# Two orders changed in a fused attention and feed-forward kernel: the output projection's place in its step, and the copy of the attention sums on ScalarE

## The chip, the cores and the metric

The kernel runs on one core of a Trainium2 chip. The metric is the device time of one execution in microseconds (us); each time below is a median of several runs, or that of one profiled execution where the text says so. The engines are named as in the profile: PE is TensorE (its matmuls), PEld its weight loads, DVE is VectorE, ACT is ScalarE, POOL is GpSimd, SP is SyncE, which here only issues DMAs.

## The reference

The input x is 4 sequences of 1024 tokens of 256 channels. The reference normalises each token and adds an attention block and a feed-forward block that both read the normalised tokens:

```python
xn = _layernorm(x, axis=-1)
x = x + attn(xn, wq, bq, wk, bk, wv, bv, wo, bo) + ffn(xn, W1, W2, W3)
```

Attention has 16 query heads of 16 channels and 2 groups of keys and values, each shared by 8 heads. Queries and keys are turned by rotary embeddings, the scores of all 1024 keys go through a softmax, and the result goes through `wo`:

```python
scores = jnp.einsum('bqhd,bkhd->bhqk', q, k_exp) * hd ** (-0.5)
attn = jax.nn.softmax(scores, axis=-1)
out = jnp.einsum('bhqk,bkhd->bqhd', attn, v_exp).reshape(b, s, d)
return out @ wo + bo
```

The feed-forward block is `W2 . fwht(silu(W1 x) * (W3 x))` with 1024 hidden channels.

## The kernel before

The first 356 us or so compute layer norm, projections and the whole feed-forward block, and write queries and keys (split into fp16 parts) to memory. The rest is attention, and the change touches only that.

**How attention is cut.** There are 8 iterations, one for each pair of a key group and a sequence. An iteration has two quads of four heads, each quad two halves of 512 queries, each half 8 tiles of 128 keys: 2 x 2 x 8 = 32 steps, numbered j. In a step PE computes the transposed scores of one key tile for four heads (`scores`, L1082), ACT takes their exponentials (L687) into one of two buffers `prob`, and one step later PE multiplies them by the values (`sums`, L1099). A column of ones in the values gives the softmax's denominators as well.

**The sums' bank.** The sums of the 8 key tiles of a half accumulate in a single PSUM bank, number 7. `save_sums` (L675, ACT) copies this bank to `osum` in SBUF when the eighth tile is in. The first sums of the next half overwrite the bank, so in `sums` PE waits on `osum_done` for that copy (L1094). The copies fall at j = 1, 9, 17 and 25, before that step's four exponentials; they serve the sums of step j-2, and the sums behind them are those of step j-1, issued in step j.

**The maxima, or first pass.** The exponentials need each query's maximum, which is found 12 steps (LEAD) ahead: for each of 32 units of a quad PE computes plain scores of 128 queries against 512 keys for two heads (an S1 entry, L1052), and DVE reduces them (L889). After every 16 units DVE joins the halves (`mleast`, L897), POOL scales and splits the result, DVE transposes it (an MT entry, L906), and SP carries it by two DMAs into the rows that `scores` reads.

**The ring.** S1 entries and the output projection (WO entries) share four PSUM banks in two slots of two banks. Entry n may be filled by PE once DVE has freed entry n-2 (`ring_free`). A WO entry is four fp32 matmuls of 128x128 with `wo` (L1058), and DVE adds its 128x1024 result to y (L910). Before WO, the sums must be normalised: DVE takes reciprocals of the denominators (an RC entry, L876), SP spreads them by DMA, and POOL multiplies (an NM entry, L568).

**The order of the work.** It is written out by hand. `ring_entries` lists each step's entries, and `ring_schedule` places them in the six places (GAPS) of a step: an entry goes behind the first scores (place 0) until the step's second S1 has come, and from then on behind the third scores (place 3). PE runs place 0: scores of head 0; 1: head 1; 2: half of the sums; 3: head 2; 4: head 3; 5: the other half of the sums. PE, DVE and POOL all walk through the same schedule, each doing its own part of an entry. S1 entries come two a step; an RC comes at j = 4, 12, 20, 28; an MT in the same four steps; WO entries come at j = 4 (first half of the queries) and j = 12 (second half), in iterations 1 to 7, and twice more in the tail. This makes 14 WO entries in the loop and 31 copies ahead of further sums.

The lines that decide on PE about a ring entry and about the sums are:

```python
pe.wait_ge(ring_free, n - 1)                   # fill, every entry
pe.wait_ge(norm_done, 2 * (i - 1) + a + 1)     # fill, WO only
pe.wait_ge(osum_done, 4 * i + s // ST)         # sums, first key tile of a half
pe.wait_ge(exp_done, QUAD * ITSTEPS * i + QUAD * (s + 1))
```

Of the kernel before, what the change touches and what calls it, by code (L numbers as in the profile page):

```python
# [23 lines left out]
ST = S // P  # L24
# [16 lines left out]
NORM_AT = (2, 10)  # L41
# [21 lines left out]
def turned_at(g):  # L63

    return [g // (STEPS // QB) - 1] if g % (STEPS // QB) == TURN_AT and g >= STEPS // QB else []


def ring_entries(j, first, last):
    g = j + LEAD
    out = []  # L70
    for half, step in enumerate(NORM_AT):
        if not first and j == step + 2:
            out += [("WO", half, 0)]
    if not (last and g // STEPS > 1):
        out += [("S1", g // STEPS, 2 * (g % STEPS)), ("S1", g // STEPS, 2 * (g % STEPS) + 1)]
    out += [("MT", m, 0) for m in turned_at(g) if not (last and m >= 2 * QB)]
    if j == 2:
        out.append(("CV", 1, 0))
    if j % ST == RECIP_AT and not (first and j == RECIP_AT):
        out.append(("RC", (j // ST - 1) % 4, 0))  # L80
    if j == STEPS + 2 and not last:
        out.append(("CV", 0, 0))
    for half, step in enumerate(NORM_AT):
        if not first and j == step:
            out += [("NM", half, 0)]
    return out


# [16 lines left out]
def ring_schedule(first, last):  # L105

    out = [[] for _ in range(GAPS * ITSTEPS)]
    for j in range(ITSTEPS):  # L110
        units = 0
        for entry in ring_entries(j, first, last):
            if entry[0] == "S1":
                units += 1
            out[GAPS * j + UNIT_AT[max(units, 1) - 1]].append(entry)
    return out
# [47 lines left out]
def build(nc, x, wqkv, bqkv, wo, bo, w1t, w3t, w2t, cos_t, sin_t, nsin_t, ident_in, had_in, out):  # L164
# [6 lines left out]
    with ExitStack() as ctx:  # L171
# [423 lines left out]
        def _(act):  # L595
# [69 lines left out]
            def save_sums(i, s):  # L665

                if s == -1:
                    i, s = i - 1, ITSTEPS - 1
                k = (s + 1) // ST
                act.wait_ge(pv_done, QB * (ITSTEPS * i + s + 1))  # L670
                if not (isinstance(i, int) and i == 0 and k == 1):

                    act.wait_ge(dens_in, 16 * (4 * i + k - 1))
                    act.wait_ge(sums_in[k % 2], 16 * QUAD * (2 * i + k // 2))
                nc.scalar.copy(osum[:, :], ps[:, 7, :]).then_inc(osum_done, 1)  # L675

            def iteration(i, first, last):
                for j in range(ITSTEPS):
                    for h in range(QUAD):
                        if h == 0 and j % ST == 1 and not (first and j == 1):  # L680
                            save_sums(i, j - 2)
                        u = QUAD * j + h
                        act.wait_ge(s2_done, QUAD * ITSTEPS * i + u + 1)
                        if h == 0 and not (first and j < 2):

                            act.wait_ge(pv_done, QB * (ITSTEPS * i + j - 1))
                        nc.scalar.activation(prob[j % 2][:, h, :], ps[:, 4 + u % 3, :], ACT.Exp,  # L687
                                             scale=scale_reg).then_inc(exp_done, 1)

            iteration(0, True, False)  # L690
            for i in range(1, NIT - 1):
                iteration(i, False, False)
            iteration(NIT - 1, False, True)
            save_sums(NIT - 1, ITSTEPS - 1)

# [475 lines left out]
```

## Time and profile before

| | us |
|---|---|
| median of 3 runs | 1053.12 (1052.73 to 1053.26) |
| profiled execution, its own time | 1052.73 |
| its span, first to last instruction | 1050.9 |
| PE busy in the span | 970.7 (92%) |
| DVE busy | 859.1 (82%) |
| ACT busy | 672.5 (64%) |
| POOL busy | 91.5 (9%) |

The span and the time of the profiled execution differ by what lies before the first and after the last instruction. The shares are means over the span, in which the feed-forward part and the attention part are very unlike. Matmuls are pipelined and their ends are modelled, so a PE shown as busy need not be at its limit; starts of instructions are the safer thing to read.

### The profile page before, as it was taken

How to read it: one execution, taken by the hardware profiler on the slowest of the kernel's cores; microseconds unless marked ns; L12 is line 12 of the kernel's file. 1: busy time of each engine (PE TensorE's matmuls, PEld its weight loads, DVE VectorE, ACT ScalarE, POOL GpSimd, SP SyncE). 2: the span in 40 equal slices, each digit the busy share in tenths (PEclk: the TensorE clock that was granted, in tenths of full speed). 3: DMA queues.
4: the chain of work that ended last, by engine and by line, in shares of the span. 5: the costliest groups of instructions: out<-in, count | busy, mean ns of one | idle time of the engine just before them, and what ended most of it. 6: DMA issues, size and time to landing. Idle time of an engine off the chain costs nothing.

```text
span 1050.9 us, 20422 instructions
## 1 busy us (share of the span) xinstructions
PE 970.7 (92%) x8180; PEld 463.1 (44%) x8180; DVE 859.1 (82%) x1156; ACT 672.5 (64%) x1244; POOL 91.5 (9%) x157
## 2 busy tenths in 40 slices
PE   3789999999999949999999999999999999999993
PEld 2578878879879802222222222222222222222222
DVE  4967586684685499999999999999999999999921
ACT  3132232241231308998898898898898898898891
POOL 4411010010110000001001000000000000000000
PEclk9899999999999958999999999999999999999996
DMA  6010110110100211112112112112121221221101
GB/s 182 21 51 1 51 51 1 51 50 2 51 22 11 74 30 43 37 44 58 34 44 59 35 44 59 32 49 54 30 55 48 72 59 42 76 61 37 59 22 51
DMA packets 52240, 48.60 MB, mean 46 GB/s; under 512 B 21168, under 2 KB 37808, under 8 KB 52144
## 3 DMA queue, kind: packets, MB, share of 16 engines
q1 hardware_dynamic: 47280, 45.46, 15.3%
q10 hardware_dynamic: 4864, 1.84, 0.7%
q8 instruction: 64, 1.05, 0.4%
q14 instruction: 32, 0.26, 0.1%
HBM read 31.78 MB, written 11.01 MB: 41 GB/s over the span
## 4 chain that ended last, share of the span: by engine, by line
PE 72%; DVE 16%; ACT 6%; issue 3%; ACTq 1%; DMA 1%; SPq 0%; POOLq 0%; DVEq 0%
PE ps L1099 26%; PE ps L950 17%; PE ps L1082 16%; PE ps L1052 9%; DVE hid_p L793 4%; PE ps L1058 3%; ACT work L687 3%; DVE work L787 3%; DVE negmax L889 3%; ACT osum L675 2%; ACT work L634 1%; DVE stats L702 1%; DVE work L740 1%; ACTq L600 1%; DVE xn L714 1%
## 5 line engine op out<-in xcount | busy, mean ns | idle before, releaser
L687 ACT ACTIVATE work<-ps 128x512 f32<-128x512 f32 x1024 | 558.8, 597 | 101.8 <-PE ps L1082 85.7
L889 DVE TENSOR_REDUCE negmax<-ps 128x2 f32<-128x1024 f32 x512 | 585.1, 1207 | 3.3 <-PE ps L1052 2.4
L1099 PE MATMUL ps<-work,v 128*32 128x256 f32 x4096 | 328.3, 392 | 10.9 <-ACT osum L675 9.9
L1082 PE MATMUL ps<-q,k 50*128 50x512 f16 x1024 | 325.9, 384 | 0.0
L1052 PE MATMUL ps<-k,w2h 48*128 48x512 f16 x1024 | 288.5, 393 | 13.8 <-DVE negmax L889 13.1
L950 PE MATMUL ps<-xnt_p,w_p 128*128 128x512 f32 x768 | 190.3, 401 | 10.9 <-DVE w_p L858 7.0
L634 ACT ACTIVATE work<-ps 128x512 f32<-128x512 f32 x64 | 38.3, 598 | 226.8 <-PE ps L950 139.1
L1099 PEld LDWEIGHTS ps<-work,v 128*32 128x32 f32 x4096 | 81.2, 108 | 226.2 <-issue 128.3
L1082 PEld LDWEIGHTS ps<-q,k 50*128 50x128 f16 x1024 | 69.8, 94 | 214.4 <-ACT work L687 191.1
L950 PEld LDWEIGHTS ps<-xnt_p,w_p 128*128 128x128 f32 x768 | 142.8, 190 | 43.1 <-DVE w_p L858 7.3
L950 PE MATMUL ps<-w2t_p,hid_p 128*128 128x256 f32 x768 | 89.7, 278 | 2.7 <-DVE hid_p L793 2.0
L950 PEld LDWEIGHTS ps<-w2t_p,hid_p 128*128 128x128 f32 x768 | 88.1, 188 | 4.7 <-DVE hid_p L793 4.7
L1052 PEld LDWEIGHTS ps<-k,w2h 48*128 48x128 f16 x1024 | 50.8, 94 | 40.7 <-DVE negmax L889 32.3
L840 DVE TENSOR_TENSOR y<-y,ps 128x256 f32<-128x256 f32 x32 | 13.5, 421 | 65.8 <-PE ps L950 65.8
L787 DVE TENSOR_TENSOR work<-work,ps 128x512 f32<-128x512 f32 x64 | 43.8, 684 | 22.4 <-PE ps L950 16.5
L793 DVE TENSOR_TENSOR hid_p<-work,hid_p 128x512 fp32r<-128x512 f32 x64 | 58.3, 910 | 0.7
L910 DVE TENSOR_TENSOR y<-y,ps 128x1024 f32<-128x1024 f32 x16 | 19.5, 1221 | 43.5 <-PE ps L1058 43.5
L554 POOL TENSOR_TENSOR mscaled<-mleast,mdown 128x16 f32<-128x16 f32 x32 | 6.9, 216 | 491.3 <-DVE mleast L897 491.3
L620 ACT CAST hid_p<-work 128x512 fp32r<-128x512 f32 x64 | 39.2, 612 | 8.2 <-DVE work L787 8.2
L1058 PE MATMUL ps<-wo_sb,x_in 128*128 128x256 f32 x128 | 33.7, 408 | 11.1 <-POOL x_in L568 11.1
L568 POOL TENSOR_TENSOR x_in<-x_in,xn 128x512 f32<-128x512 f32 x16 | 20.3, 1271 | 195.3 <-DMA xn<-recip_rows 195.3
L1058 PEld LDWEIGHTS ps<-wo_sb,x_in 128*128 128x128 f32 x128 | 24.1, 198 | 18.0 <-issue 15.1
(72 smaller groups left out, 409.8 us busy)
## 6 DMA issues: line engine op xcount, KB each, us to landing
qk_parts<-qkp SPq DMA_DIRECT2D x16, 384.0 KB, 2.9
w2h<-qk_parts SPq DMA_DIRECT2D x96, 64.0 KB, 2.8
k<-qk_parts SPq DMA_DIRECT2D x192, 32.0 KB, 1.9
q<-qk_parts SPq DMA_DIRECT2D x96, 64.0 KB, 2.3
x_in<-in_x SPq DMA_DIRECT2D x8, 512.0 KB, 3.2
x_in<-osum SPq DMA_DIRECT2D x128, 32.0 KB, 1.9
xn<-recip_rows SPq DMA_DIRECT2D x32, 128.0 KB
out<-y SPq DMA_DIRECT2D x3, 1024.0 KB, 6.0
```

The source lines that it names most:

```text
L620: nc.scalar.copy(hid_p[0][:, c, :], sg[c % 2][:, :]).then_inc(hid_hi, 1)
L634: nc.scalar.activation(sg[c % 2][:, :], ps[:, c % 2, :], ACT.Silu).then_inc(silu_done, 1)
L675: nc.scalar.copy(osum[:, :], ps[:, 7, :]).then_inc(osum_done, 1)
L687: nc.scalar.activation(prob[j % 2][:, h, :], ps[:, 4 + u % 3, :], ACT.Exp, scale=scale_reg).then_inc(exp_done, 1)
L787: nc.vector.tensor_tensor(sg[c % 2][:, :], sg[c % 2][:, :], ps[:, 2 + c % 2, :], ALU.mult).then_inc(hid_done, 1)
L793: nc.vector.tensor_tensor(hid_p[1][:, c, :], sg[c % 2][:, :], hid_p[0][:, c, :].bitcast(F32), ALU.subtract).then_inc(hid_lo, 1)
L889: nc.vector.tensor_reduce(negmax[m % 2][:, half, :, j, t % (ST // QB)], two, AX.X, ALU.max, negate=True).then_inc(ring_free, 1)
L950: m = pe.matmul(out, left[a], right[b], start=(first and n == 0), stop=(last and n == 2))
L1052: m = pe.matmul(two[:, e, :], q1[p][rows, j, t * P:(t + 1) * P], k1[p][rows, half * 512:(half + 1) * 512], start=True, stop=True)
L1058: m = pe.matmul(two[:, t // 2, (t % 2) * D:(t % 2 + 1) * D], attnt[:, a, t * P:(t + 1) * P], wo_sb[:, ds(g, 1), :].rearrange("p a n -> p ( ...
L1082: pe.matmul(ps[:, 4 + u % 3, :], k2[p][rows, kt * P:(kt + 1) * P], q2[p][rows, h // 2, half * 512:(half + 1) * 512], start=True, stop=True ...
L1099: m = pe.matmul(ps[VW * h:VW * (h + 1), 7, cols], v2[p][:, kt, :], prob[s % 2][:, h, cols], start=(kt == 0 and c == 0), stop=(kt == ST - 1 ...
```

## The change

Two orders are changed, and no instruction is added or removed. In the steps that have a WO entry (j = 4 and j = 12), it is now listed last instead of first. By the rule of places it moves from place 0, ahead of the step's first S1, to place 3, behind the step's second S1; on DVE it also comes behind that step's MT and RC. And ACT now makes the copy `save_sums` behind the first of the four exponentials of its step instead of ahead of it.

```diff
 def ring_entries(j, first, last):
     g = j + LEAD
     out = []
-    for half, step in enumerate(NORM_AT):
-        if not first and j == step + 2:
-            out += [("WO", half, 0)]
     if not (last and g // STEPS > 1):
         out += [("S1", g // STEPS, 2 * (g % STEPS)), ("S1", g // STEPS, 2 * (g % STEPS) + 1)]
     out += [("MT", m, 0) for m in turned_at(g) if not (last and m >= 2 * QB)]
@@
     for half, step in enumerate(NORM_AT):
         if not first and j == step:
             out += [("NM", half, 0)]
+        if not first and j == step + 2:
+            out += [("WO", half, 0)]
     return out
@@
             def iteration(i, first, last):
                 for j in range(ITSTEPS):
                     for h in range(QUAD):
-                        if h == 0 and j % ST == 1 and not (first and j == 1):
+                        if h == 1 and j % ST == 1 and not (first and j == 1):
                             save_sums(i, j - 2)
```

## Rows read from the trace of the kernel before

**Rows 1.** Busy time by engine in one 80 us stretch, then granted clock.

```profile
560.00:640.00 80.00, 78.76 (x790) 22.02 (x788) 77.25 (x81) 71.56 (x133) 5.14 (x14) 1.00 0.18 47
```

**Rows 2.** Costliest groups, two of WO: busy, mean ns, idle before, releaser.

```profile
L910 DVE TENSOR_TENSOR y<-y,ps 128x1024 f32<-128x1024 f32 x16 | 19.5, 1221 | 43.5 <-PE ps L1058 43.5
...
L1058 PEld LDWEIGHTS ps<-wo_sb,x_in 128*128 128x128 f32 x128 | 24.1, 198 | 18.0 <-issue 15.1
```

**Rows 3.** Who waited for the copy, L675 (us, times).

```profile
  PE ps L1099: 9.9, 31
```

**Rows 4.** The chain that ended last: start, length, what (sums behind two copies).

```profile
597.24 0.64 PE ps L1099 x8
615.97 0.64 PE ps L1099 x8
```

**Rows 5.** Timeline of PE's matmuls, 617 to 636 us: start, length.

```profile
617.65 0.39 PE L1082 MATMUL ps<-q,k 50*128 50x512 f16 x1
...
618.19 0.64 PE L1099 MATMUL ps<-work,v 128*32 128x256 f32 x8
...
623.76 0.64 PE L1099 MATMUL ps<-work,v 128*32 128x256 f32 x8
...
635.38 0.60 PE L1052 MATMUL ps<-k,w2h 48*128 48x512 f16 x2
```

**Rows 6.** Timeline of ACT around the copy at j = 9.

```profile
574.95 0.59 ACT L687 ACTIVATE work<-ps 128x512 f32<-128x512 f32 x1
575.42 0.59 ACT L675 COPY osum<-ps 128x512 f32<-128x512 f32 x1
```

**Rows 7.** Timeline of PE around the same copy.

```profile
575.16 0.39 PE L1082 MATMUL ps<-q,k 50*128 50x512 f16 x1
...
576.07 0.64 PE L1099 MATMUL ps<-work,v 128*32 128x256 f32 x8 [0.28 <-ACT osum L675]
```

**Rows 8.** Timeline of all engines around the WO entry at j = 4.

```profile
561.40 1.99 PE L1058 MATMUL ps<-wo_sb,x_in 128*128 128x256 f32 x8
...
562.10 0.17 DVE L897 TENSOR_TENSOR mleast<-negmax 128x16 f32<-128x16 f32 x1
...
563.33 0.39 PE L1052 MATMUL ps<-k,w2h 48*128 48x512 f16 x2
...
563.44 1.22 DVE L910 TENSOR_TENSOR y<-y,ps 128x1024 f32<-128x1024 f32 x1 [1.17 <-PE ps L1058]
563.56 0.38 PE L1082 MATMUL ps<-q,k 50*128 50x512 f16 x1
...
563.98 0.60 ACT L687 ACTIVATE work<-ps 128x512 f32<-128x512 f32 x1 [1.87 <-PE ps L1082]
...
566.84 0.20 DVE L906 STREAM_TRANSPOSE mturned<-mparts 128x32 f16<-128x32 f16 x1
...
567.19 5.67 DVE L889 TENSOR_REDUCE negmax<-ps 128x2 f32<-128x1024 f32 x5
...
568.40 0.10 PEld L1052 LDWEIGHTS ps<-k,w2h 48*128 48x128 f16 x2 [0.22 <-DVE negmax L889]
```

**Rows 9.** Timeline of DVE, narrow windows within 568 to 642 us.

```profile
568.27 1.20 DVE L889 TENSOR_REDUCE negmax<-ps 128x2 f32<-128x1024 f32 x1
...
583.08 0.17 DVE L897 TENSOR_TENSOR mleast<-negmax 128x16 f32<-128x16 f32 x1
...
588.31 13.64 DVE L889 TENSOR_REDUCE negmax<-ps 128x2 f32<-128x1024 f32 x12
...
604.38 0.18 DVE L897 TENSOR_TENSOR mleast<-negmax 128x16 f32<-128x16 f32 x1
604.47 2.35 DVE L889 TENSOR_REDUCE negmax<-ps 128x2 f32<-128x1024 f32 x2
...
634.68 2.57 DVE L889 TENSOR_REDUCE negmax<-ps 128x2 f32<-128x1024 f32 x2
```

**Rows 10.** Timeline of SP around the copies at j = 9.

```profile
577.99 0.61 SPq L430 DMA_DIRECT2D dens<-osum  x1
```

## The prediction

> **What bounds the kernel now.** I read the busy time by stretch first, then the costliest groups, then who waits for the copy, and last the timelines of PE, DVE and ACT about one copy and one WO entry. In 80 us of steady attention DVE is busy 77.25, PE 78.76 by its modelled ends and ACT 71.56, at a granted clock of 1.00 [rows 1]. Three engines are close together, so the order in which they hand work over decides.
>
> *PE's pace.* A half-step (scores, an S1, scores, half of the sums) takes (623.76 - 618.19)/5 = 1.113 us where PE waits for nothing; the first scores are issued 0.54 before the sums [rows 5], so the next first scores come 0.57 behind the sums.
>
> *DVE's pace.* Twelve reduces take 13.64, the last of them 1.20: (13.64 - 1.20)/11 = 1.131 us each [rows 9]. DVE is the slower by 0.018 a half-step, and it also does mleast, MT and RC. So in a group of 8 steps without WO, DVE sets the time (18.73 from 597.24 to 615.97, [rows 4]) and PE waits to fill the ring.
>
> *The margin between them.* When the ring is full, an S1 fill is issued 0.13 after DVE's previous reduce starts (568.27 to 568.40, [rows 8, 9]). A fill at 635.38 was wanted by a starved DVE at once, and its reduce ends at 634.68 + 2.57 = 637.25, so it starts 1.23 earlier, about 636.02: 0.64 from fill to reduce [rows 5, 9]. A reduce wanted 1.13 after the previous one leaves 1.13 - 0.13 - 0.64 = 0.36. PE can be late by about that much before DVE stands still.
>
> *The copy.* The sums behind a copy start 0.91 after the step's first scores (575.16 to 576.07), not 0.54: a stall of 0.37 [rows 7]. It uses the margin up. In one group of four it is a little more: two reduces take 2.57 instead of the 2.35 beside it, so DVE stands 0.22 [rows 9]. The shown waits, 9.9 over 31 copies, are small [rows 3].
>
> *WO.* DVE stands 43.5 us in all ahead of 16 additions [rows 2]; in the loop, 1.25 at j = 4 (562.10 + 0.09 to 563.44, where 0.09 is mleast to the next operation, 604.38 to 604.47) [rows 8, 9].
>
> **The change part by part.** Nothing is added or removed; two waits move.
>
> *The copy, behind one exponential.* The chain to the next sums becomes: first scores at 0; the exponential starts 0.42 later (563.56 to 563.98, ACT idle, [rows 8]); the copy 0.47 after it, which is what ACT took from an exponential's start to the copy's; the copy lasts 0.59 [rows 6]; the sums follow its end by 0.06 (576.01 to 576.07, [rows 6, 7]). Sum 1.54, a stall of 1.00 instead of 0.37: +0.63 a copy. Behind the waiting sums on PE stand the third and fourth scores and the next S1, so both ACT and DVE starve after it. No other work of PE can fill the gap, as PE issues in order. Bounds: 0.47, if the exponential starts where the copy did; 0.63 as above.
>
> *What of it DVE's margin hides.* In a group without WO the margin is full again at each copy, since DVE's extra operations give PE time. Fill at 0.13 after a reduce, next fill 1.113 + 1.00 later, ready at +0.64: 2.88, wanted at 2 x 1.131 = 2.26. DVE stands 0.62 where it stood 0. In the group at the iteration's end it stood 0.22 and will stand about 0.8: +0.6. The margin that covers the old 0.37 is spent by it; nothing is left to hide the new 0.63.
>
> *WO, moved behind the second S1.* In the group of j = 4, up to the WO nothing differs but the shift from the copy before. Old: PE goes to WO at 561.40 and on to the next S1 at 563.33, 1.93 later [rows 8], without waiting, as entry n-2 was an S1 long freed. New: entry n-2 is this step's first S1. PE reaches WO a half-step and an S1 later, about 562.7, but DVE starts that S1's reduce only at 562.10 + 0.09 = 562.19, the next at 563.32, and PE may fill at 563.32 + 0.13 = 563.45. So PE waits about 0.75, with the fourth scores and the second half of the sums queued behind it, and ACT and the next step behind those. The fourth scores come at 563.45 + 1.93 = 565.38, the sums 0.31 later (0.54 less the 0.23 from an S1 to its scores, 563.33 to 563.56, [rows 8]), the next S1 fill 0.57 after them, at 566.26, and its reduce at 566.90. DVE had that reduce at 567.19 [rows 8], so DVE gains 0.29. On DVE the WO data come at 563.45 + 2.03 = 565.48; its second reduce ends at 564.45 and MT and RC take 0.35 (566.84 to 567.19, [rows 8]), so it stands 0.68, not 1.25, and some 0.2 more between the add's end (565.48 + 1.22) and the S1.
>
> DVE's gain does not reach the end. From 566.26 PE runs nine half-steps (10.02) and the stall 1.00 to the fill behind the copy at j = 9: 577.28. The old one came 0.58 behind the sums of 576.07: 576.65 [rows 7]. So the group ends 0.63 later; with the old stall it would end at 576.65, 0.00 later. Moving WO alone is worth nothing here: what DVE stops waiting, PE waits.
>
> The group of j = 12, in the same way: mleast at 583.08 [rows 9], reduces at 583.17 and 584.30, WO 584.43, next PE instruction 586.36, S1 587.24, fill behind the copy 587.24 + 10.02 + 1.00 = 598.26, against 597.24 + 0.58 = 597.82 [rows 4]: +0.44; WO alone would give -0.19.
>
> No row shows a WO waiting for DVE. From the reduce's start to WO's I take an S1's 0.13, as it is the same semaphore ahead of a weight load [rows 8]; a whole fp32 load of 0.20 behind the wait [rows 2] would make it 0.33. The upper end costs 14 x 0.2 = 2.8. Less than 0.13 is excluded, as the slot is freed only at the end of a reduce.
>
> Moved past: on DVE, MT and RC come ahead of WO. MT waits for POOL's split of mleast; the groups without WO have the same mleast, two reduces (604.38, 604.47, 2.35 long, [rows 9]) and MT in a row today, without a wait there. RC at j = 12 needs the denominators' DMA, issued at 577.99 [rows 10], over 7 us ahead of 585.6 (584.30 + 1.13 and MT); SP's next work (maxima, spreading) starts earlier than now, and no engine waits for it. POOL issues nothing for WO. The output stores wait for two more ring entries, some 2 us, in mid-kernel.
>
> **The sum.** One iteration: 0.62 + 0.6 + 0.63 + 0.44 = 2.29. Iterations 1 to 6: 13.7. Iteration 0, with the copy at j = 1 of iteration 1 and no WO: 3 x 0.62 + 0.6 = 2.5. Iteration 7: 0.63 + 0.44, and at its last copy, where S1 have run out and ACT sets the pace, the lower bound 0.47: 1.5. Together +17.7, on 1052.73 of the profiled execution, of which 1050.9 is the span: 1070.4. The median of the runs lies 0.39 above that execution; I say 1070.6.
>
> **The rivals.**
> *DVE sets the end alone* (faster). DVE is 97% busy, ACT has 8 us of 80 to spare [rows 1]. If the late copy stays under the margin, so that PE's lateness is made up, only DVE's gaps count: 1.25 at each of 14 WO becomes 0.68, -8: 1045. It decides for this if the stall is below about 0.36; against it, the stalls of today already starve DVE by 0.22 in one group of four [rows 9]. The Trainium skill argues for this rival: "Perfetto Trace Analysis", Identifying the Most-Contended Engine, holds that a kernel gains by its most occupied engine and warns that matmul busy time says little; DVE's 77.25 of 80 agrees with it as to the engine [rows 1], and by that rule the time would be the 1045.
>
> *The copy counts only beside WO.* Groups without WO absorb it because DVE's pace rules there: only 0.63 + 0.44 an iteration, +7.5: 1060.6. For it, PE waits for DVE there today; against it, the margin is one reduce deep and not a group.
>
> *Nothing changes.* If the exponential and the copy overlapped so far that the sums start as before, and WO only trades PE's wait for DVE's: 1053. Against it, ACT works in order and the sums wait for the copy's end.
>
> *RC blocks DVE.* Ahead of WO, a late denominator DMA would stop DVE and, through the ring, PE. The copy is 0.6 later, RC about 2.5 earlier than now (585.6 for about 588.1, ahead of the 588.31 of [rows 9]); the DMA would have to take over 7 us from issue. If it were 1 late at each of 14 WO: 1084.
>
> **How the numbers follow.** Forecast 0.78; DVE alone 0.08; copy only beside WO 0.06; nothing 0.04; RC 0.04. The lower bound of the copy (0.47 for 0.63, 31 times) takes 5 off, and a margin 0.1 deeper 3 more: 1062. The upper of the WO start adds 2.8, and 0.07 more a copy 2: 1075.5. Range 1060 to 1076, which holds the forecast's own range and the second rival. A measurement of this kernel tells a change over 0.2% from none: faster 0.08, same 0.04, slower 0.88.
>
> **What would show it.** In the changed profile: the sums behind a copy about 1.54 after the step's first scores; groups without WO near 19.35 (18.73 + 0.62) between copies instead of 18.73; DVE idle ahead of L889 by 0.6 to 0.9 behind every copy; the wait ahead of L910 down to about 0.7; PE waiting about 0.75 for a reduce ahead of L1058. The prediction is wrong if the sums start less than 1.2 behind the scores, if the WO add's gap closes fully, or if the granted clock leaves 1.00 in the loop through PE's new gaps.

## The result and the profile after

The changed kernel takes 1072.63 us (median of 4 runs, 1071.53 to 1073.46) against 1053.19 of the kernel before beside it: a ratio of 1.0183, with a 95% interval of 1.0166 to 1.0201. That is +19.4 us where the forecast had +17.5. The traces below are of one execution of each kernel, of 1074.32 and 1052.73.

Every line number of the changed kernel is one less than in the kernel before (the sums are L1098, the copy L674, the WO matmuls L1057, the reduces L888, the WO add L909).

First the stretch that answers to [rows 1]: all three engines are less busy than they were, at the same granted clock of 1.00. The work is the same; the waits have grown.

```profile
560.00:640.00 80.00, 75.00 (x766) 20.70 (x768) 75.36 (x79) 69.70 (x129) 5.16 (x14) 1.00 0.17 44
```

The costliest groups, for [rows 2], with the reduces added (idle before and its releaser behind the bar). DVE's wait for WO fell from 43.5 to 35.3; in exchange DVE now stands 25.8 ahead of its reduces, where it stood 3.3, and PE's weight loads for WO stand 15.2 for a reduce. The first line is of the kernel before, the others of the changed one.

```profile
L889 DVE TENSOR_REDUCE negmax<-ps 128x2 f32<-128x1024 f32 x512 | 585.1, 1207 | 3.3 <-PE ps L1052 2.4
```

```profile
L888 DVE TENSOR_REDUCE negmax<-ps 128x2 f32<-128x1024 f32 x512 | 588.0, 1213 | 25.8 <-PE ps L1051 25.8
...
L909 DVE TENSOR_TENSOR y<-y,ps 128x1024 f32<-128x1024 f32 x16 | 19.5, 1222 | 35.3 <-PE ps L1057 35.3
...
L1057 PEld LDWEIGHTS ps<-wo_sb,x_in 128*128 128x128 f32 x128 | 24.1, 198 | 30.4 <-DVE negmax L888 15.2
```

Who waited for the copy, for [rows 3]: 29.8 us instead of 9.9, by the same 31 sums.

```profile
  PE ps L1098: 29.8, 31
```

The chain that ended last, at five copies in a row, for [rows 4]. The groups are 19.37, 19.44, 21.78 and 21.68 long, 82.27 together; in the kernel before the same four were 18.73, 18.83, 21.12 and 21.17, or 79.85. The first block continues the chain of the kernel before behind the 615.97 of [rows 4], the second is the changed kernel's. Both begin at j = 17, so the first two groups are without WO and the last two with it.

```profile
634.80 0.64 PE ps L1099 x8
...
655.92 0.64 PE ps L1099 x8
...
677.09 0.64 PE ps L1099 x8
```

```profile
605.70 0.64 PE ps L1098 x8
625.07 0.64 PE ps L1098 x8
644.51 0.64 PE ps L1098 x8
...
666.29 0.64 PE ps L1098 x8
...
687.97 0.64 PE ps L1098 x8
```

ACT and then PE and DVE around a copy at j = 9, for [rows 6] and [rows 7]. The exponential now comes first, at 582.89, 0.42 behind its scores; the copy follows at 583.38, and the sums start at 584.01, 1.54 behind the first scores. The S1 at 582.47 is the last that DVE has; the next is filled at 584.59, and DVE starts it at 585.24 after a gap. The last block is DVE ahead of that gap: two reduces from 582.14, each 1.13 after the other, so the next was wanted at 584.40 and comes 0.84 late.

```profile
582.89 0.60 ACT L686 ACTIVATE work<-ps 128x512 f32<-128x512 f32 x1
583.38 0.58 ACT L674 COPY osum<-ps 128x512 f32<-128x512 f32 x1
```

```profile
582.47 0.39 PE L1081 MATMUL ps<-q,k 50*128 50x512 f16 x1
582.47 0.60 PE L1051 MATMUL ps<-k,w2h 48*128 48x512 f16 x2
...
584.01 0.64 PE L1098 MATMUL ps<-work,v 128*32 128x256 f32 x8 [0.94 <-ACT osum L674]
...
584.59 0.60 PE L1051 MATMUL ps<-k,w2h 48*128 48x512 f16 x2
...
585.24 2.36 DVE L888 TENSOR_REDUCE negmax<-ps 128x2 f32<-128x1024 f32 x2 [0.75 <-PE ps L1051]
```

```profile
582.14 2.35 DVE L888 TENSOR_REDUCE negmax<-ps 128x2 f32<-128x1024 f32 x2
```

All engines around the WO at j = 4, for [rows 8]. WO now waits 0.66 for a reduce, the WO add stands 0.61 (by this view, from the end of RC) instead of 1.17, and 0.21 follow ahead of the next reduce. ACT stands 2.59 where it stood 1.87.

```profile
569.47 2.35 DVE L888 TENSOR_REDUCE negmax<-ps 128x2 f32<-128x1024 f32 x2
...
570.75 1.99 PE L1057 MATMUL ps<-wo_sb,x_in 128*128 128x256 f32 x8 [0.66 <-DVE negmax L888]
...
572.78 1.22 DVE L909 TENSOR_TENSOR y<-y,ps 128x1024 f32<-128x1024 f32 x1 [0.61 <-PE ps L1057]
...
573.10 0.60 ACT L686 ACTIVATE work<-ps 128x512 f32<-128x512 f32 x1 [2.59 <-PE ps L1081]
...
574.21 3.49 DVE L888 TENSOR_REDUCE negmax<-ps 128x2 f32<-128x1024 f32 x3 [0.21 <-PE ps L1051]
```

### The profile page after: what moved, and what is told of

Same layout as the page of the kernel before. It is cut to its first block, busy times and chain, and to the rows that moved or that the text cites. A ratio compares the mean times of both kernels' runs of the same rounds, so it can differ in the third digit from the quotient of the medians.

```text
span 1072.5 us, 20422 instructions
## 1 busy us (share of the span) xinstructions
PE 965.3 (90%) x8180; PEld 461.8 (43%) x8180; DVE 863.0 (80%) x1156; ACT 674.8 (63%) x1244; POOL 91.8 (9%) x157
## 3 DMA queue, kind: packets, MB, share of 16 engines
q1 hardware_dynamic: 47280, 45.46, 15.2%
## 4 chain that ended last, share of the span: by engine, by line
PE 65%; DVE 24%; ACT 5%; issue 3%; ACTq 1%; DMA 1%; SPq 0%; POOLq 0%; DVEq 0%
PE ps L1098 22%; PE ps L949 17%; PE ps L1081 14%; DVE negmax L888 11%; PE ps L1051 8%; DVE hid_p L792 4%; PE ps L1057 3%; DVE work L786 3%; ACT osum L674 2%; ACT work L686 1%; ACT work L633 1%; DVE stats L701 1%; DVE work L739 1%; ACTq L599 1%; DVE xn L713 1%
## 5 line engine op out<-in xcount | busy, mean ns | idle before, releaser
L888 DVE TENSOR_REDUCE negmax<-ps 128x2 f32<-128x1024 f32 x512 | 588.0, 1213 | 25.8 <-PE ps L1051 25.8
L1098 PE MATMUL ps<-work,v 128*32 128x256 f32 x4096 | 327.8, 392 | 30.8 <-ACT osum L674 29.8
L1081 PE MATMUL ps<-q,k 50*128 50x512 f16 x1024 | 319.4, 384 | 0.0
L1051 PE MATMUL ps<-k,w2h 48*128 48x512 f16 x1024 | 299.4, 393 | 13.4 <-DVE negmax L888 12.6
L1098 PEld LDWEIGHTS ps<-work,v 128*32 128x32 f32 x4096 | 81.2, 108 | 243.1 <-issue 128.9
L1081 PEld LDWEIGHTS ps<-q,k 50*128 50x128 f16 x1024 | 65.7, 94 | 218.6 <-ACT work L686 190.7
L1057 PE MATMUL ps<-wo_sb,x_in 128*128 128x256 f32 x128 | 33.7, 408 | 19.8 <-POOL x_in L567 11.5
L909 DVE TENSOR_TENSOR y<-y,ps 128x1024 f32<-128x1024 f32 x16 | 19.5, 1222 | 35.3 <-PE ps L1057 35.3
L1057 PEld LDWEIGHTS ps<-wo_sb,x_in 128*128 128x128 f32 x128 | 24.1, 198 | 30.4 <-DVE negmax L888 15.2
```

The costliest lines, as they stand in the source:

```text
L888: nc.vector.tensor_reduce(negmax[m % 2][:, half, :, j, t % (ST // QB)], two, AX.X, ALU.max, negate=True).then_inc(ring_free, 1)
L1051: m = pe.matmul(two[:, e, :], q1[p][rows, j, t * P:(t + 1) * P], k1[p][rows, half * 512:(half + 1) * 512], start=True, stop=True)
L1057: m = pe.matmul(two[:, t // 2, (t % 2) * D:(t % 2 + 1) * D], attnt[:, a, t * P:(t + 1) * P], wo_sb[:, ds(g, 1), :].rearrange("p a n -> p ( ...
L1081: pe.matmul(ps[:, 4 + u % 3, :], k2[p][rows, kt * P:(kt + 1) * P], q2[p][rows, h // 2, half * 512:(half + 1) * 512], start=True, stop=True ...
L1098: m = pe.matmul(ps[VW * h:VW * (h + 1), 7, cols], v2[p][:, kt, :], prob[s % 2][:, h, cols], start=(kt == 0 and c == 0), stop=(kt == ST - 1 ...
```

## The experiments

Two runs take the change apart, two move the copy's price up and down, and the rest try PE's order and the length of a WO fill. Each ratio is to the kernel before, run on the same chip.

**WO alone.** The diff of the change without its last hunk: `if h == 0 and j % ST == 1` stays.

> Only the WO entry is moved; the copy stays ahead of the first exponential. Theory (PE's wait for the slot takes the place of DVE's wait for WO): groups of j = 4 about 21.1 us between copies as before, of j = 12 about 0.2 shorter, 7 iterations, so -1 us: about 1052, DVE's gap ahead of the WO add 0.7 instead of 1.25. Rival 'DVE alone sets the end': -0.57 at each of 14 WO, about 1045. Rival 'the moved WO is what made the kernel slower': 1065 or more.

Measured: 1054.79, ratio 0.9997 (0.9987 to 1.0008): no change. The waits of this kernel (total, times, longest) show the trade. DVE waits 34.9 for WO instead of 43.5, and PE's loads wait 15.2 for a reduce ahead of WO, which they did not before. The copy's wait is about that of the kernel before (10.4 for 9.9). The groups with WO are 21.15 and 21.06 long, where they were 21.12 and 21.17.

```profile
DVE y L909 <- PE ps L1057: 34.9, 16, 14.2
...
PEld ps L1057 <- DVE negmax L888: 15.2, 14, 1.2
...
PE ps L1098 <- ACT osum L674: 10.4, 31, 0.6
```

The rival in which DVE alone sets the end falls: its largest gap was halved (by the idle times listed, 0.61 at each of the 14 WO instead of 1.17 and 1.30) and the time stood still.

**The copy alone.**

```diff
-                        if h == 0 and j % ST == 1 and not (first and j == 1):
+                        if h == 1 and j % ST == 1 and not (first and j == 1):
```

> Only the copy is moved behind the first exponential; WO stays first in its step. Theory (each copy makes PE's sums 0.63 later and DVE's margin is already used up): every group about 0.6 longer, 31 copies, about +19 us: 1072, as slow as both changes together. Rival 'the copy counts only beside WO': +8, 1061. Rival 'the moved WO is the cause': within 3 us of before.

Measured: 1073.84, ratio 1.0178 (1.0162 to 1.0193), within the interval of both together. The chain at five copies: groups of 19.37, 19.45, 21.76 and 21.80, so the groups without WO lose as much as those with it (0.64 and 0.62, 0.64 and 0.63). The second rival, that the copy counts only beside WO, falls with that.

```profile
604.23 0.64 PE ps L1099 x8
623.60 0.64 PE ps L1099 x8
643.05 0.64 PE ps L1099 x8
...
664.81 0.64 PE ps L1099 x8
...
686.61 0.64 PE ps L1099 x8
```

**The copy one exponential later still.** `h == 2` instead of `h == 1`, WO as before.

> WO as before; the copy behind the second exponential, one exponential (0.47 to 0.49 us) later than in the changed kernel. Theory: with the margin gone every further 0.48 of lateness lands on the end in full, 31 x 0.48 = 15 us above the run with the copy moved by one: about 1087, sums 2.0 us behind the step's first scores. Rival 'other slack takes part of it up' (ACT or DVE catches up within the group): less than half of the 15, below 1079.

Measured: 1100.49, ratio 1.0430 (1.0414 to 1.0446), 26.7 us above the run with the copy moved by one. The expected 15 are there: the sums start 2.04 to 2.09 behind the first scores, and most groups are 0.49 longer (19.86 instead of 19.37, 19.94 instead of 19.45). But six of the 30 groups are a further 1.5 longer, as the one from 545.72 to 567.15, 21.43 where others in its place take 19.94. In the stretches in which they begin, the granted clock is not 1.00; it falls to the lower of its two levels for a part of them:

```profile
545.72 0.64 PE ps L1099 x8
...
567.15 0.64 PE ps L1099 x8
```

```profile
545.00:550.00 5.00, 4.29 (x34) 0.90 (x36) 3.32 (x3) 2.83 (x6) 0.00 (x0) 0.70 0.36 87
...
565.00:570.00 5.00, 3.52 (x42) 0.92 (x40) 3.75 (x4) 3.85 (x8) 1.05 (x1) 1.00 0.06 11
...
610.00:615.00 5.00, 3.54 (x27) 0.65 (x24) 3.06 (x3) 2.65 (x5) 0.00 (x0) 0.68 0.10 21
```

A seventh such fall comes behind the last of the 31 copies, where no group follows. Each of the seven follows one of the long waits of PE for the copy; most such waits bring no fall, as that at 565 to 570, and why some do and others do not stays open. The profiled executions of the two runs differ by 24.7 (1097.59 and 1072.90): 30 x 0.49 = 14.7 are the copy's chain, 6 x 1.5 = 9.0 lie in the groups with a fall, and 1.0 lies behind the last copy. The medians differ by 2 more; what those executions hold no trace shows. "TensorE: Matmul & The Clock Gate" of the Trainium skill, in its section on a second HAM failure mode (HAM is the block that gates PE's clock), tells of a kernel in which frequent short idle times of PE between groups of matmuls made its clock go back and forth between the two levels. This run shows falls where the sums are delayed by 1.5 us (2.04 - 0.54), and the changed kernel, with delays of 1.0, shows none between its first and its last copy.

**The changed kernel with late sums.** In the steps with a copy, the third scores and the second S1 go ahead of the first half of the sums.

```diff
+                    late = j % ST == 1
...
+                    elif late and k == SUMS_AT[0]:
+                        pass
...
+                    if late and k == UNIT_AT[1]:
+                        sums(i, first, j - 1, 0)
```

> The changed kernel, and in the four steps with a copy PE issues the third scores and the second S1 ahead of the first half of the sums, so that they don't stand behind the wait for the copy. Theory (the cost is what is queued behind the waiting sums): the sums still start 1.55 us behind the first scores, but PE's loss falls from 1.0 to 0.7 and DVE is fed meanwhile; 0.3 less for each of 31 copies, about 1063. Rival 'the wait itself costs, whatever PE's order': 1072 as the changed kernel.

Measured: 1067.93, ratio 1.0115 (1.0100 to 1.0131), 7 us better than the changed kernel by the ratios, where 9 were expected. The wait itself is not all that costs: the sums still start 1.55 behind the first scores (582.29 to 583.84), as in the changed kernel, and the time is less. What is left of the loss goes with the next S1, which is still filled late.

```profile
582.29 0.39 PE L1081 MATMUL ps<-q,k 50*128 50x512 f16 x1
...
583.24 0.39 PE L1051 MATMUL ps<-k,w2h 48*128 48x512 f16 x2
...
583.84 0.64 PE L1098 MATMUL ps<-work,v 128*32 128x256 f32 x8 [0.21 <-ACT osum L674]
...
585.31 0.39 PE L1051 MATMUL ps<-k,w2h 48*128 48x512 f16 x1
```

**The kernel before with late sums.** The same diff on the kernel before.

> The kernel before, with the third scores and the second S1 issued ahead of the first half of the sums in the four steps with a copy. Theory: PE then reaches the sums 0.85 us behind the first scores, and the copy is done at 0.91, so the stall of 0.37 falls to 0.06 and the 0.22 and 0.03 that DVE stands an iteration go: -1.7 us of 1053, ratio 0.998. Rival 'DVE is not starved by the copy today': no change.

Measured: 1061.79, ratio 1.0085 (1.0071 to 1.0100): slower, a miss. The wait for the copy is gone, but the second S1 comes to a full ring and waits 0.33 for a reduce, now ahead of the sums; then the sums, the fourth scores and the other half of the sums all stand between it and the next S1.

```profile
579.76 0.39 PE L1052 MATMUL ps<-k,w2h 48*128 48x512 f16 x2 [0.33 <-DVE negmax L889]
580.08 0.64 PE L1099 MATMUL ps<-work,v 128*32 128x256 f32 x8
580.65 0.39 PE L1082 MATMUL ps<-q,k 50*128 50x512 f16 x1
580.97 0.64 PE L1099 MATMUL ps<-work,v 128*32 128x256 f32 x8
...
581.55 0.60 PE L1052 MATMUL ps<-k,w2h 48*128 48x512 f16 x2
582.19 1.23 DVE L889 TENSOR_REDUCE negmax<-ps 128x2 f32<-128x1024 f32 x1 [0.22 <-PE ps L1052]
```

The two runs give one rule. A reduce is wanted every 1.13, and the margin is 0.36, so DVE stands by what the distance between two S1 fills exceeds 1.49. Here it is 581.55 - 579.76 = 1.79, or 0.30, and DVE's starts show 0.30; in the run before it 585.31 - 583.24 = 2.07, or 0.58, and they show 0.59. What counts is how much PE does or waits between two fills, whatever the wait is for. The 1.49 holds where the first of the two fills came to a full ring, about 0.13 after a reduce started, as in both of these. In the changed kernel at j = 9 that fill (582.47) came 0.33 after the reduce (582.14), so 0.20 of the margin was spent before the copy, and 1.49 - 0.20 = 1.29 is the distance to exceed: 584.59 - 582.47 = 2.12 exceeds it by 0.83, and DVE's start shows 0.84.

**The changed kernel with the sums last.** The first half of the sums goes behind all four scores: `if late and k == SCORES_AT[3]` in the diff above.

> The changed kernel, with the first half of the sums issued behind all four scores in the steps with a copy, so that only the sums stand behind the wait. Theory: PE has 1.08 us of other work before it comes to the sums, which may start at 1.55: a loss of 0.47 instead of 1.0 for each of 31 copies, near DVE's margin: about -15 us from the changed kernel, ratio to before 1.004. Rival 'the copy's lateness costs by itself': not below the 1.0115 of the run with only the third scores ahead.

Measured: 1052.47, ratio 0.9983 (0.9972 to 0.9994): the whole loss is gone, though the copy is as late as in the changed kernel. The sums (577.54) start 1.55 behind the first scores, and the distance between the S1 fills is 578.55 - 576.94 = 1.61, so DVE should stand 0.12, and its starts show 0.14. A copy as late as in the changed kernel thus costs nothing when only the sums stand behind it: its lateness costs through what PE has queued behind the wait.

```profile
575.99 0.39 PE L1081 MATMUL ps<-q,k 50*128 50x512 f16 x1
...
576.94 0.39 PE L1051 MATMUL ps<-k,w2h 48*128 48x512 f16 x2
577.17 0.38 PE L1081 MATMUL ps<-q,k 50*128 50x512 f16 x1
...
577.54 1.07 PE L1098 MATMUL ps<-work,v 128*32 128x256 f32 x16
...
578.55 0.60 PE L1051 MATMUL ps<-k,w2h 48*128 48x512 f16 x2
```

**WO cut in two.** Each WO entry becomes two of one bank, in two steps, each first in its step as WO was; DVE adds 512 columns for each. The diff shows the order and PE's part.

```diff
-        if not first and j == step + 2:
-            out += [("WO", half, 0)]
+        if not first and j - step - 2 in (0, 1):
+            out += [("WO", half, j - step - 2)]
...
-                    for t in range(4):
-                        m = pe.matmul(two[:, t // 2, (t % 2) * D:(t % 2 + 1) * D],
-                                      attnt[:, a, t * P:(t + 1) * P],
+                    for t in range(2):
+                        m = pe.matmul(two[:, 0, t * D:(t + 1) * D],
+                                      attnt[:, a, (2 * b + t) * P:(2 * b + t + 1) * P],
```

> The kernel before, with each WO entry cut into two entries of one bank, the first at j = 4 and the second at j = 5 (12 and 13), each first in its step; DVE adds twice 512 columns. Theory (WO costs because its fill of 1.93 us is longer than the one reduce of 1.13 that DVE has meanwhile): DVE's two gaps are about 0.3 each instead of one of 1.25, the groups with WO are shorter by 0.4 (then PE sets the end through the copy's stall), 14 times: -5.5 us, ratio 0.995. Rival 'PE's total work sets these groups': no change, or slower by DVE's second addition, ratio 1.000 to 1.002.

Measured: 1051.86, ratio 0.9979 (0.9968 to 0.9989), less than half of what was expected. DVE's gaps in the loop are 0.30, one in four 0.44, about as expected; but the groups with WO are only 0.18 shorter. The half fill takes PE 1.06 (562.23 to 563.29), not half of 1.93.

```profile
562.23 1.13 PE L1058 MATMUL ps<-wo_sb,x_in 128*128 128x256 f32 x4
...
563.29 0.39 PE L1052 MATMUL ps<-k,w2h 48*128 48x512 f16 x2
563.39 0.69 DVE L910 TENSOR_TENSOR y<-y,ps 128x512 f32<-128x512 f32 x1 [0.30 <-PE ps L1058]
```

**The cut WO with late sums.** Both diffs.

> The cut WO and the late sums together. Theory: without the copy's stall PE no longer holds the groups with WO; -0.62 in each of 14, and -1.7 as in the run with late sums alone: about -10 us, ratio 0.990, faster than both kernels. Rival: the two gains are the same gain, ratio 0.995.

Measured: 1058.28, ratio 1.0041 (1.0027 to 1.0054), a miss. The groups without WO are 19.05 and 18.92 long, as in the kernel before with late sums, so the same loss is in them; with WO they are 21.11 and 21.12, longer than with the cut WO alone (20.94 and 20.99).

**Only the third scores ahead of the sums,** on the kernel before and on the cut WO; the second S1 stays behind the sums.

```diff
+                    if late and k == SUMS_AT[0]:
+                        scores(i, first, j, 2)
                     if k in SCORES_AT:
-                        scores(i, first, j, SCORES_AT.index(k))
+                        if not (late and k == SCORES_AT[2]):
+                            scores(i, first, j, SCORES_AT.index(k))
```

> The kernel before, with only the third scores ahead of the first half of the sums in the steps with a copy; the second S1 stays behind these sums. Theory (the run with late sums lost because its second S1 came to a full ring and PE waited for the slot ahead of the sums): this loss goes, ratio 0.999 to 1.000; the sums start 0.91 behind the first scores as before. Rival 'any scores put ahead of the sums upset the exchange with ACT': still 1.004 or more.

Measured: 1053.72, ratio 1.0003 (0.9994 to 1.0012). As expected, the loss of the late sums is gone, so it lay in the S1 and not in the scores.

> The cut WO with the third scores ahead of the first half of the sums in the steps with a copy. Theory: with WO cut, PE's pace holds the groups with WO, and the 0.31 us that PE wins at each copy goes to them: about -0.25 in each of 14 beyond the cut WO alone, ratio 0.994 to 0.996, faster than both kernels. Rival 'DVE holds these groups': 0.998, as the cut WO alone.

Measured: 1050.73, ratio 0.9972 (0.9962 to 0.9982), the fastest kernel here, but hardly below the cut WO alone (0.9979). The groups with WO, 20.94 and 20.99 long, are as they were. So PE's 0.31 is not carried to the next WO, and the number is that of the rival. But that DVE holds these groups is not shown: in the one from 576.95 to 597.94 DVE is busy 20.14 of 20.99 and PE, by its modelled ends, 20.85. What holds them now was not tried.

## Why the prediction was right, and where its sizes were off

**The copy's chain** was forecast at 1.54 and is 1.54 to 1.55 at j = 9 and 25. At j = 1 and 17 it is 1.60: there the sums start 0.10 behind the copy's end instead of 0.05 (605.02 + 0.58 to 605.70 in the changed kernel). These sums are also the first of a quad and have one more wait in the code; whether that is the 0.05 was not tried. The kernel before had the same 0.10, and the prediction read its chain at j = 9 alone.

**What the margin hides: nothing.** The groups without WO were forecast at +0.62 and +0.6 and are +0.64 and +0.61. The run with the copy alone shows the same, and the run with the sums last shows that it is PE's queue that turns the copy's lateness into DVE's. The forecast of 0.62 for DVE took the margin as full, and at j = 25 it is: DVE's reduce comes 0.62 late there. At j = 1, 9 and 17 of the changed kernel the margin was partly spent before, and DVE stands 0.83 to 0.88.

**WO.** PE's wait of about 0.75 and DVE's gap of 0.68 and some 0.2 are there: 0.66 and 0.61 by the idle times listed, which run from the end of the instruction before. The bound chosen for WO's start was right: 0.15 behind the start of the reduce (569.47 + 1.13 to 570.75) where 0.13 was taken. WO alone was forecast to be worth nothing and is 0.9997; its two groups were forecast at 0.00 and -0.19 and are +0.03 and -0.11.

**The sum.** The groups with WO were forecast at +0.63 and +0.44 and are +0.66 and +0.51, so the mis-sized term is the group of j = 12, by 0.07, most of it the 0.05 of the copy's chain at j = 17. An iteration has +2.42 instead of +2.29. (The last step of the forecast's sum is 0.2 short: 1070.4 and 0.39 make 1070.8, not 1070.6.) The profiled executions differ by 21.6: 3.0 ahead of the sums behind the first copy, 18.1 from there to those behind the 31st (613.4 - 595.3), where the forecast had 17.1 (its 17.7 less one copy), and 0.5 behind them. The 3.0 was not forecast: the first reduce of attention came at 371.5 instead of 368.5, in code that the change does not touch. With WO alone it came at 367.9, with the copy alone at 369.5, and over all profiled executions from 367.8 to 371.5. So executions differ there, and how much of the 19.4 between the medians is of this kind no trace shows.

**The rivals.** That DVE sets the end alone was wrong here: DVE was busy 77.25 of 80 us, its largest gap was halved with WO alone, and nothing was won. The page of the Trainium skill that the prediction named for this rival, "Perfetto Trace Analysis", Identifying the Most-Contended Engine, has one optimise the most occupied engine first; halving that engine's largest gap did not pay here. RC did not block DVE: no wait for the denominators shows ahead of the 14 WO of the loop.

## What to carry to other kernels

Between two engines coupled by a short ring, read the distance between two fills, not the length of a wait: the consumer stands by what this distance exceeds its own period and what is left of the ring's margin, and a wait may be long for free if the producer does its other work ahead of it. A copy that frees an accumulator is worth an early place on an engine with time to spare, and where it must be late, the work that depends on it goes last in its step. A gap closed by moving an entry behind a slot that is not yet free only changes the engine that waits.

## What was not expected of the hardware

Delays of the sums by 1.5 us, one in each group of 8 steps and the longest of three doses, were followed seven times in 31 by a fall of the granted clock to its lower level, in a stretch that otherwise ran at 1.00; six of these falls cost 1.5 us each, between two copies. Delays of 1.0 us were followed by none. Two matmuls fewer in a fill did not halve it: half of a WO took PE 1.06 us and the whole 1.93.
